# The leaky activation between two resampling filters, made by one ScalarE instruction

### What is the reference?

```python
def _L1_conv_ref(x, bias, up_filter, down_filter):   # x: [16, 512, 32, 32], normed
    y = _upfirdn2d_sep(x, up_filter, 2, 1, (11, 10, 11, 10), 4.0)    # 12 taps a side
    y = y + bias[None, :, None, None]
    y = jnp.where(y >= 0, y, y * 0.2) * sqrt(2.0)
    y = jnp.clip(y, -256.0, 256.0)
    return _upfirdn2d_sep(y, down_filter, 1, 2, (0, 0, 0, 0), 1.0)
...
x = x + _L0_conv_ref(_gn(x), ...)
x = x + _L1_conv_ref(_gn(x), ...)
```

### What was edited?

ScalarE makes the leaky activation in one instruction (`Prelu` with a slope of 0.2 for negative values) straight from the bank into the ring. The second read of the bank by VectorE or ScalarE, the buffer of the scaled copies, POOL's sums and the split of the steps between POOL and VectorE are gone. The clamp and the release of the bank wait for the ScalarE instruction.

```diff
@@ POOL
-                    if s in POOL_STEPS:
-                        pool.wait_ge(up_read[1], up_reader(b, s)[1])
-                        y = ypt[:, s % RING, :]
-                        pool.tensor_tensor(y, y, up_fifth[:, s % 2, :], ALU.add).then_inc(y_sum, 1)
@@ ScalarE
-                def relu(s):
+                def leaky(s):
                     act.wait_ge(up_made, STEPS * b + s + 1)
-                    bank = psum[:, 6 + s % 2, :]
-                    if s in POOL_STEPS:
-                        before = [k for k in POOL_STEPS if k <= s - 2 and k % 2 == s % 2]
-                        if before:
-                            act.wait_ge(y_sum, len(POOL_STEPS) * b + POOL_STEPS.index(before[-1]) + 1)
-                        copy(up_fifth[:, s % 2, :], bank, SLOPE)
-                    done = act.activation(ypt[:, s % RING, :], bank, ACT.Relu, scale=1.0 - SLOPE)
-                    done.then_inc(up_read[1] if s in POOL_STEPS else relu_ready, 1)
+                    act.activation(ypt[:, s % RING, :], psum[:, 6 + s % 2, :], ACT.Prelu, alpha=SLOPE).then_inc(leaky_ready, 1)
@@ VectorE
-                def leaky(s):
-                    dve.wait_ge(relu_ready, up_reader(b, s)[1])
-                    y = ypt[:, s % RING, :]
-                    dve.scalar_tensor_tensor(y, psum[:, 6 + s % 2, :], SLOPE, y, ALU.mult, ALU.add).then_inc(up_read[0], 1)
                 def clamp(s):
-                    if s in POOL_STEPS:
-                        dve.wait_ge(y_sum, len(POOL_STEPS) * b + POOL_STEPS.index(s) + 1)
-                    else:
-                        dve.wait_ge(up_read[0], up_reader(b, s)[1])
+                    dve.wait_ge(leaky_ready, STEPS * b + s + 1)
                     y = ypt[:, s % RING, :]
                     dve.tensor_scalar(y, y, CLAMP / ROOT2, -CLAMP / ROOT2, ALU.min, ALU.max).then_inc(y_ready, 1)
...
-                    if s not in POOL_STEPS:
-                        leaky(s)
@@ TensorE, up(s)
                     if s >= 2:
-                        reader, times = up_reader(b, s - 2)
-                        pe.wait_ge(up_read[reader], times)
+                        pe.wait_ge(leaky_ready, STEPS * b + s - 1)
```

More of the change, by code:

```diff
@@ L116 @@
 RING = 4
-VECTOR_STEPS = (0, 3, 13, 22, 23, 26, *range(28, 34), 36, 40, STEPS - 2, STEPS - 1)
-POOL_STEPS = [s for s in range(STEPS) if s not in VECTOR_STEPS]
 LAST_BN_AT, STAT1_AT, NORM1_AT, PAD1_AT = 1, 2, 3, 9
@@ L146, in z_bank @@
     return 2 * ((3 * pair + z) % 2) + c
[L149 to L154, removed]
 def down_part(patch):
@@ L282, in build @@
         ypt = reg_y[:, 0:RING * HALF].rearrange("p (s c) -> p s c", c=HALF)
-        up_fifth = reg_y[:, 3 * CT * HALF:3 * CT * HALF + 2 * HALF].rearrange("p (s c) -> p s c", c=HALF)
         agg = sb("agg", [P, HEADS // 2, PAIR])
@@ L358, in build @@
         win_made, win_high, win_low = sem("win_made"), sem("win_high"), sem("win_low")
-        up_made, relu_ready = sem("up_made"), sem("relu_ready")
-        up_read, y_sum = [sem("up_read_dve"), sem("up_read_act")], sem("y_sum")
+        up_made, leaky_ready = sem("up_made"), sem("leaky_ready")
         bias_in, bias_split, bias_stored = sem("bias_in"), sem("bias_split"), sem("bias_stored")
@@ L984, in win_copy @@
                     copy(win_hi[0:WIN_N, s % 2, :], psum[0:WIN_N, 4 + s % 2, :]).then_inc(win_high, 1)
-                def relu(s):
+                def leaky(s):
                     act.wait_ge(up_made, STEPS * b + s + 1)
-                    bank = psum[:, 6 + s % 2, :]
-                    if s in POOL_STEPS:
-                        before = [k for k in POOL_STEPS if k <= s - 2 and k % 2 == s % 2]
-                        if before:
-                            act.wait_ge(y_sum, len(POOL_STEPS) * b + POOL_STEPS.index(before[-1]) + 1)
-                        copy(up_fifth[:, s % 2, :], bank, SLOPE)
-                    done = act.activation(ypt[:, s % RING, :], bank, ACT.Relu, scale=1.0 - SLOPE)
-                    done.then_inc(up_read[1] if s in POOL_STEPS else relu_ready, 1)
+                    act.activation(ypt[:, s % RING, :], psum[:, 6 + s % 2, :], ACT.Prelu, alpha=SLOPE).then_inc(leaky_ready, 1)
                 win_copy(0)
                 win_copy(1)
-                relu(0)
+                leaky(0)
                 for s in range(STEPS):
@@ L1005, in image @@
                     if s + 1 < STEPS:
-                        relu(s + 1)
+                        leaky(s + 1)
                     if PAD1_AT <= s < PAD1_AT + PADS:
@@ L1929, in prior @@
                     elif g < 4:
-                        reader, times = up_reader(b, STEPS - 1 - (STEPS - 1 - g) % 2)
-                        pe.wait_ge(up_read[reader], times)
+                        pe.wait_ge(leaky_ready, STEPS * b + STEPS - (STEPS - 1 - g) % 2)
                     else:
```

### What does the profiler show before the change?

How to read it: one execution, slowest core, us unless ns; L and a number is a source line. 1 busy time by engine, 2 the same in 40 slices (tenths; PEclk the granted TensorE clock), 3 DMA queues, 4 the chain that set the end, 5 groups by cost and what they waited for, 6 DMA issues and landing times.

```text
span 573.9 us, 7958 instructions; the slowest of 8 cores (562.0 to 573.9 us)
## 1 busy us (share of the span) xinstructions
PE 507.3 (88%) x2954; PEld 439.1 (77%) x2954; DVE 364.9 (64%) x764; ACT 253.2 (44%) x447; POOL 223.2 (39%) x297
## 2 busy tenths in 40 slices
PE   0097979888899999788998999988999999999996
PEld 0054779877488887676998999977678888999996
DVE  3744348895532379989874657898432267576874
ACT  0310433283330036576683743364421026897673
POOL 4311064565251005554463405468242004774041
PEclk9996998999999999989997999999999999999998
DMA  6814552000100113001060110000110000010102
GB/s 163 193 46 153 139 183 73 2 0 22 35 21 32 47 37 111 2 1 38 5 194 0 52 39 1 0 2 1 42 35 5 1 1 1 2 38 0 38 1 75
DMA packets 21811, 26.23 MB, mean 46 GB/s; under 512 B 10280, under 2 KB 11032, under 8 KB 21772
## 3 DMA queue, kind: packets, MB, share of 16 engines
q1 hardware_dynamic: 12796, 17.29, 10.0%
q10 hardware_dynamic: 8976, 8.42, 5.4%
HBM read 19.14 MB, written 4.90 MB: 42 GB/s over the span
## 4 chain that ended last, share of the span: by engine, by line
PE 59%; DVE 20%; DMA 10%; ACT 2%; ACTq 2%; POOL 2%; issue 2%; SPq 1%; DVEq 0%; POOLq 0%
PE psum L1564 53%; PE psum L1839 5%; DMA reg_a<-in_w2T 3%; DMA reg_a<-in_w1T 3%; ACTq L843 2%; DVE reg_f_r L1433 2%; DMA x<-filter_scratch 2%; DVE reg_y L1476 2%; DVE reg_y L1119 2%; DVE reg_f_r L415 1%; DVE reg_a_r L1353 1%; DVE reg_a L1292 1%; DVE reg_y L1276 1%; DMA agent_scratch<-reg_m 1%; DVE reg_m_r L1353 1%
## 5 line engine op out<-in xcount | busy, mean ns | idle before, releaser
L797 POOL TENSOR_TENSOR reg_y<-reg_y 128x512 f32<-128x512 f32 x58 | 75.5, 1303 | 87.3 <-ACT reg_y L996 87.3
L1433 DVE TENSOR_TENSOR reg_f_r<-psum,reg_f_r 117x512 fp32r<-117x512 f32 x90 | 61.7, 687 | 45.7 <-ACT reg_f_r L814 45.4
L1564 PEld LDWEIGHTS psum<-op_dn,reg_y 128*128 128x128 f32 x512 | 67.7, 194 | 11.3 <-DVE reg_y L1476 6.2
L814 ACT ACTIVATE reg_f_r<-psum 117x512 fp32r<-117x512 f32 x90 | 53.6, 598 | 43.5 <-PE psum L1839 43.5
L1564 PE MATMUL psum<-op_dn,reg_y 128*128 128x117 f32 (+5 forms) x512 | 68.2, 276 | 3.1 <-DVE reg_y L1476 3.1
L1564 PE MATMUL psum<-reg_a_r,reg_f_r 128*128 128x392 f32 x264 | 64.7, 345 | 4.2 <-DVE reg_a_r L1353 2.8
L1564 PE MATMUL psum<-reg_f_r,op_up 119*128 119x512 f32 x192 | 61.5, 429 | 4.0 <-DVE reg_f_r L1433 3.9
L996 ACT ACTIVATE reg_y<-psum 128x512 f32<-128x512 f32 x90 | 53.6, 595 | 9.9 <-PE psum L1564 7.6
L1839 PE MATMUL psum<-ident,reg_a 128*117 128x128 f32 x360 | 56.8, 282 | 0.2
L1564 PEld LDWEIGHTS psum<-reg_a_r,reg_f_r 128*128 128x128 f32 x264 | 48.0, 189 | 5.7 <-issue 4.4
L1839 PEld LDWEIGHTS psum<-ident,reg_a 128*117 128x117 f32 x360 | 46.3, 185 | 1.6 <-DVE x L1448 1.0
(11 more groups left out here) (202 smaller groups left out, 1075.8 us busy)
## 6 DMA issues: line engine op xcount, KB each, us to landing
xin<-in_x SPq DMA_DIRECT2D x8, 512.0 KB, 5.1
reg_a<-in_x_turned SPq DMA_DIRECT2D x4, 1024.0 KB, 9.3
out<-x SPq DMA_DIRECT2D x16, 256.0 KB
reg_a<-in_proj ACTq DMA_DIRECT2D x1, 1024.0 KB, 10.0
reg_a<-in_w1T ACTq DMA_DIRECT2D x1, 1024.0 KB, 14.5
reg_y<-in_pwT ACTq DMA_DIRECT2D x1, 1024.0 KB, 17.3
w_k<-in_wk ACTq DMA_DIRECT2D x1, 1024.0 KB, 9.6
w_q<-in_wq ACTq DMA_DIRECT2D x1, 1024.0 KB, 13.6
```

Of the source, the lines that this page charges most:

```text
L797: pool.tensor_tensor(y, y, up_fifth[:, s % 2, :], ALU.add).then_inc(y_sum, 1)
L814: return act.activation(out_, in_, ACT.Copy, scale=scale)
L1433: dve.tensor_tensor(win_lo[0:WIN_N, s % 2, :], psum[0:WIN_N, 4 + s % 2, :], win_hi[0:WIN_N, s % 2, :].bitcast(F32), ALU.subtract).then_inc ...
L1564: return pe.matmul(out_, lhsT, rhs, start=start, stop=stop, **kw)
```

### How fast was the old version?

| of the slowest core, profiled | |
|---|---|
| span of the profiled execution (its own time is not listed apart from the three runs) | 573.9 us; 562.0 to 573.9 over the cores |
| TensorE matmul busy | 507.3 us (88%), 2954 matmuls |
| TensorE weight load busy | 439.1 us (77%) |
| VectorE busy | 364.9 us (64%), 764 instructions |
| ScalarE busy | 253.2 us (44%), 447 instructions |
| POOL busy | 223.2 us (39%), 297 instructions |
| mean granted clock of TensorE, this core | 0.971 |
| share of the chain of waits | TensorE 59%, VectorE 20%, DMA 10%, ScalarE 2%, POOL 2% |

### What was predicted before the run?

The prediction took VectorE to bound the first image's patch loop and TensorE the second's. It summed 577.4 - 8 - 2 - 0.7 + 1 = 567.7 us, 8 times in 10 between 559.5 and 575.5 us.

### Faster or slower?

Faster: a run takes 3.1% less time than it did.

The kernel takes 558.18 us (median; 557.77 to 559.48) against 577.01 us before: a ratio of 0.9685, 95% interval [0.9655, 0.9715], faster by 18.8 us.

The account below looks back on a forecast made before the run.

Parts of the forecast that it names:

- VectorE, not TensorE, sets the pace of the first loop: First image's patch loop: VectorE busy about 27 of 30 us; 13.1 us is TensorE waiting on or stretched by VectorE's order.
- POOL's sums slow VectorE: Whole program: 58 sums of about 1303 ns slow VectorE; four-element norm operations take 748 ns against 150 in a neighbouring group.
- VectorE's leaky steps, its second reads of the bank at 5 x 678 ns in that stretch, are a second source of the gain: First image's patch loop: dropping VectorE's leaky step removes 5 times 678 ns of its load in the profiled stretch.
- 8 of the 13.1 us that TensorE lost from 230 to 290 us come back, and 2 us in the rest of the first loop: First image's patch loop: 8 us of TensorE's 13.1 us return, and the rest of that loop gives 2 us more.
- The two-deep window buffers: First image's patch loop: they still bind copy, rest and matmul together, so only 8 of 13.1 us return.
- The second image's loop gives only 0.7 us: Second image's patch loop: bound by TensorE, it gains only the shorter last step, about one leaky of 0.7 us.
- 1 us for changes of ScalarE's tables: ScalarE: switching function tables between exponentials and the new activation costs 1 us, set against the gains.
- The rival, an activation of twice 595 ns that releases the bank late: All 90 steps: each loses about 0.2 us more than it gains, kernel near 590 us; given little weight, no separate chance.

### Why was the prediction right in direction and too small?

The main cause of the gain is that POOL's 58 sums of 1.3 us no longer hold up VectorE, which feeds TensorE in the first image's patch loop. With the whole change in place and the sums run beside it for nothing, the kernel took 571.75 us instead of 558.18: 13.6 of the 18.8 us, of which 10.4 lie in the first loop on cores at full clock. With seven short POOL operations in place of each sum, POOL about as busy, the ratio to before was 0.9701 against 0.9685 for the change.

- *VectorE, not TensorE, sets the pace of the first loop.* Right. TensorE's weight loads from 230 to 290 us rose from 352 to 434 when VectorE's operations shrank.
- *POOL's sums slow VectorE.* Right, and read from the right sign: four-element operations at 748 ns beside like ones at 150 fell to 151 ns. The traces show a hold, not a slower rate: an operation that took 0.99 us ended at 239.38 us, and the sum beside it at 239.36. By the Trainium skill, SBUF — State Buffer, section "Who interferes with whom", a VectorE instruction with two SBUF inputs contends with a GpSimd (POOL) instruction that reads SBUF but not with one that only writes it, `tensor_scalar` can contend through its two-port mode, and whoever issues first keeps the shared pair of ports for the whole instruction. The traces agree: beside POOL's writes the four-element operations with two inputs took 144 ns and the clamp, a `tensor_scalar`, 743 ns; beside its sums groups of small two-input operations averaged 148 to 546 ns and the clamp 494.
- *VectorE's leaky steps, its second reads of the bank at 5 x 678 ns in that stretch, are a second source of the gain.* Small. With them kept and POOL's sums gone the kernel took 559.2 us, 1.0 us above the change by the medians and 1.3 to 3.0 by the two loops; taking them away with the sums kept bought 2.3 us (574.7 against 577.0). That they lay in steps where VectorE had room is argued from the rows.
- *8 of the 13.1 us that TensorE lost from 230 to 290 us come back, and 2 us in the rest of the first loop.* Mis-sized; this is the step that failed. These 10 us were 18.6 on the slowest core (first loop 112.9 to 94.3 us). The two-deep window buffers, which were to keep 5 us, bind little: at 434 loads in 60 us, 352 take 48.7, so 11.3 of the 13.1 came back, and the rest of the loop gave the other 7.3 instead of 2. On a core that had kept its full clock the whole loop gave 12.3 us, not far from the 10.
- *What the sum left out: the slow cores.* The profiled row gave the granted clock as 0.94 in one of the two stretches, and the prediction passed over it. A core that kept 1.00 through the first loop needed 106.6 us before; the two slowest needed 112.9 and 113.6. On both a sum came late, as POOL was still at the second image's small convolution; TensorE stood still for 1.7 and 2.0 us, and its clock fell to 0.50 after that, for about 7 and 10 us. After the change the longest wait of TensorE in the loop is 0.3 us, the clock is 1.00 there on all cores, and all eight take 94.3 us. The metric is the slowest core, so the 6.3 us between the core at full clock and the slowest came back as well. How they divide between wait and clock was not isolated: the core at full clock had itself waited 2.05 us earlier in the loop, and one with a mean clock of 0.97 took only 106.8 us.
- *The second image's loop gives only 0.7 us.* Too small, but by little: 1.4 (88.0 to 86.6 us).
- *1 us for changes of ScalarE's tables.* Wrong: one table load of 1.28 us is in the profile before and after, none was added.
- *The rival, an activation of twice 595 ns that releases the bank late.* It did not occur: the new one takes 597 ns. A second read of the bank by ScalarE, put back alone, left the time at 558.6 us, so the bank was not what was waited for.

What stays open: between the kernel with the whole change and sums that no step waits for (571.75 us) and the one before (577.0) lie 5.2 us. With the sums in the way of the steps again and ScalarE's double read, but without VectorE's reads, the kernel took 574.7. At full clock the first loop is 104.7 us with sums that nothing waits for and 104.1 with sums in the way, so the difference lies in the slow cores: a late sum was waited for on five of the sixteen cores of the two kernels with sums in the way, whose first loops took 110.2 to 115.1 us, and on none with sums that nothing waits for, whose longest first loop is 107.2. No run took away only the late sums or only the low clock.

### What carries over to other kernels?

When tiny operations of one engine take five times as long in one group as in the next, look at what runs beside them: here they ended within 0.02 us of the POOL operation beside them. Moving elementwise work from VectorE to POOL is not free while VectorE paces a stage, however idle POOL is; operations of POOL of 0.2 us cost little here where those of 1.3 us cost 13.6 us. And where the metric is the slowest core, compare the cores before summing waits: on one core a wait of 2 us was followed by 10 us of TensorE at half its clock, on another one as long was not, and the slowest core gained 18.6 us where one at full clock gained 12.3.

### What had not been expected of the hardware

POOL's writes hold a different set of VectorE's operations than its sums do. Beside writes of 1.4 us on average the clamp (one input and constants, 128 x 512) took 743 ns on average and up to 2.2 us, while four-element operations with two inputs took 144 ns; beside sums both kinds were held. Even a four-element operation with one input was held for 1.12 us by a write. And nearly equal amounts of extra VectorE time cost very different amounts of the kernel: 13.6 us for 19.3 us beside the idle sums, and 1.0 us by the medians (1.3 to 3.0 by the loops) for 18.9 us of reads. That this depends on where in the loop they fell is argued, not shown.
